# Attention: ScalarE reads six of the turned token tiles one half head later, ahead of that half head's exponentials

## The edit

Two of the four token tiles (xt 2 and 3) and all four context tiles (ct 0 to 3) are named in READ_AHEAD. ScalarE reads such a tile not behind the exponentials of the slot in which TensorE turns it, but at the head of the next slot, ahead of that slot's exponentials. The copy out of psT of the slot left is then no longer behind the read. TensorE's and VectorE's programs stay as they were.

```diff
         READ_LATER = {("q", 1): 2, ("v", 0): 1}
+
+        READ_AHEAD = (("xt", 2), ("xt", 3), ("ct", 0), ("ct", 1), ("ct", 2), ("ct", 3))
         READS = {}
...
+                def turned(slot, late):
+                    for kind, k, b in READS.get(slot, []):
+                        n = batch_of(kind, k, slot, i, prev, cur, nxt)
+                        if n is not None and ((kind, k) in READ_AHEAD) == late:
+                            job(kind, k, b, n)
+
                 for slot, h, half in slots():
+                    turned(slot - 1, True)
                     if cur:
                         exponentials(i, h, half)
-                    for kind, k, b in READS.get(slot, []):
-                        n = batch_of(kind, k, slot, i, prev, cur, nxt)
-                        if n is not None:
-                            job(kind, k, b, n)
+                    turned(slot, False)
                     if slot == WEIGHTS_AT and not cur and nxt:
```

## The program it belongs to

```python
q = split_heads(queries @ Wq + bq)          # queries = layernorm(x), 16 heads of 32
k = split_heads(keys @ Wk + bk)             # keys = values = ctx_1024
v = split_heads(values @ Wv + bv)
scores = jnp.einsum('bhqd,bhkd->bhqk', q, k) / jnp.sqrt(jnp.float32(HD))
scores = jnp.where(mask, jnp.float32(-1000000000000000.0), scores)
attn = jax.nn.softmax(scores, axis=-1)
ctx = jnp.einsum('bhqk,bhkd->bhqd', attn, v)
x = x + jnp.tanh(g_xattn[0]) * (ctx.transpose(0, 2, 1, 3).reshape(b, sq, d) @ Wo + bo)
...                                         # then a feed-forward part with chosen experts
```

## Where the time went without the edit

| | |
|---|---|
| median of 3 runs | 2863.61 us (2859.39 to 2865.98) |
| profiled execution, its own time | 2866.24 us |
| its span | 2864.7 us |
| TensorE (PE) busy | 2718.9 us, 95% |
| ScalarE (ACT) busy | 2013.9 us, 70% |
| VectorE (DVE) busy | 1780.6 us, 62% |

### One profiled run, no edit

The page is one execution under the profiler, slowest core; times in us unless marked ns, Lnnn a source line. Parts: engine busy times, 40 slices in busy tenths (PEclk is TensorE's granted clock), DMA queues, the critical chain, the costliest instruction groups (busy, mean ns, idle before and its releaser), DMA issues. The chain is left out here.

```text
span 2864.7 us, 51001 instructions
## 1 busy us (share of the span) xinstructions
PE 2718.9 (95%) x15264; PEld 2119.0 (74%) x15264; DVE 1780.6 (62%) x3832; ACT 2013.9 (70%) x3481; POOL 373.8 (13%) x487
## 2 busy tenths in 40 slices
PE   6899999999999999999999999958999999999999
PEld 5676776777767777777677776637888888888887
DVE  5566656666566565665666656547666766676664
ACT  5777878777778787877777777736555655565553
POOL 1011111111111111111111111111110011001110
PEclk9999999999999999999999999979999999999999
DMA  5233323333333233332433333323323332333231
GB/s 157 68 89 104 104 73 104 91 99 93 82 106 98 82 93 98 92 103 66 115 84 96 92 88 95 86 77 126 107 89 137 108 107 88 134 108 110 88 130 47
DMA packets 139064, 280.13 MB, mean 98 GB/s; under 512 B 37248, under 2 KB 37248, under 8 KB 138816
## 3 DMA queue, kind: packets, MB, share of 16 engines
q1 hardware_dynamic: 116688, 206.78, 24.0%
q0 software_dynamic: 22256, 72.12, 8.5%
HBM read 144.55 MB, written 33.55 MB: 62 GB/s over the span
## 5 line engine op out<-in xcount | busy, mean ns | idle before, releaser
L532 DVE CUSTOM_DVE_ANT_0 a_prob<-a_psS,a_maskb 128x512 f32<-128x512 f32 x1024 | 666.5, 689 | 684.1 <-PE a_psS L344 654.3
L465 ACT ACTIVATE a_prob<-a_prob,a_nbias 128x512 f32<-128x512 f32 x1024 | 732.0, 717 | 111.0 <-DVE a_nbias L532 96.3
L474 ACT ACTIVATE a_pT<-a_psT 128x1024 f32<-128x1024 f32 x512 | 523.4, 1022 | 113.8 <-PE a_psT L352 109.8
L352 PE MATMUL a_psT<-a_ident,a_prob 128*128 128x128 f32 x4096 | 543.1, 276 | 55.3 <-ACT a_pT L474 53.7
L352 PEld LDWEIGHTS a_psT<-a_ident,a_prob 128*128 128x128 f32 x4096 | 472.2, 142 | 135.1 <-ACT a_pT L474 72.5
L344 PE MATMUL a_psS<-a_k_stack,a_q_stack 96*128 96x512 f32 x1024 | 373.5, 443 | 20.9 <-DMA a_k_stack<-a_k_st_lo 13.0
L363 PE MATMUL a_psC<-a_pT,a_v 128*32 128x512 f32 x2048 | 234.8, 599 | 7.1 <-ACT a_pT L474 7.1
L862 PE MATMUL f_lin<-f_xnT_hi,f_w_hi 128*128 128x512 f32 x512 | 200.0, 391 | 13.3 <-DVE f_w_lo L1072 13.3
L862 PE MATMUL f_lin<-f_hT_hi,f_w_hi 128*128 128x512 f32 x512 | 204.7, 400 | 0.0
L862 PE MATMUL f_lin<-f_hT_hi,f_w_lo 128*128 128x512 f32 x512 | 200.0, 391 | 0.0
L862 PE MATMUL f_lin<-f_xnT_lo,f_w_hi 128*128 128x512 f32 x512 | 199.8, 390 | 0.0
(11 more groups left out here) (147 smaller groups left out, 4643.4 us busy)
## 6 DMA issues: line engine op xcount, KB each, us to landing
f_raw<-in_L_ffn_W SPq DMA_DIRECT2D x128, 512.0 KB, 5.7
a_q_stack<-a_q_st_hi SPq DMA_DIRECT2D x512, 64.0 KB, 2.0
a_k_stack<-a_k_st_hi SPq DMA_DIRECT2D x512, 64.0 KB, 2.0
a_tile<-in_x POOLq DMA_DIRECT2D x96, 256.0 KB, 4.2
a_tile<-in_ctx POOLq DMA_DIRECT2D x64, 256.0 KB, 2.9
a_q_stack<-a_q_st_lo SPq DMA_DIRECT2D x256, 64.0 KB, 2.0
a_k_stack<-a_k_st_lo SPq DMA_DIRECT2D x256, 64.0 KB, 2.0
f_base<-x SPq DMA_DIRECT2D x16, 1024.0 KB, 5.6
```

The costliest lines, as they stand in the source:

```text
L352: mm = nc.tensor.transpose(psT[:, qt % 2, kt * P:(kt + 1) * P], prob[:, qt, kt * P:(kt + 1) * P], ident[:])
L465: nc.scalar.activation(prob[:, qt], prob[:, qt], ACT.Exp, bias=nbias[:, h % 2, qt:qt + 1], scale=-1.0, accum_out=rsum[:, qt, h:h + 1]).the ...
L474: nc.scalar.activation(out, psT[:].rearrange("p q (k c) -> p q k c", k=TT), ACT.Copy).then_inc(t_evac, 1)
L532: nc.vector.tensor_tensor_reduce(prob[:, qt], psS[:, qt % 2], maskb[:, qt], -SCALE, 3e38, ALU.add, ALU.min, nbias[:, h % 2, qt:qt + 1]).th ...
```

## Timing with the edit

New time over old: 1.0035, so close to no change.

The changed kernel takes 2871.72 us (median of 14 runs, 2866.18 to 2875.69) against 2861.61 us before (14 runs in the same comparison): ratio 1.0035, 95% interval [1.0023, 1.0047]. It is slower by 10 us. The prediction had given its largest chance, 0.63, to the same time.

What follows compares the result with a forecast made beforehand. It took ScalarE to bound half heads 21 to 26, then head 12's stack DMA: 0.96 us sooner becomes 0.96 us more waiting, near 0, with 2 us allowed as net gain; 2861.5 us predicted, range 2851 to 2872.

Steps and rivals of the forecast that it cites:

- its largest chance, 0.63, to the same time: Whole kernel: chances of 0.22 faster, 0.63 the same and 0.15 slower, around 2861.5 us.
- ScalarE sets the pace in the half heads (slots) 21 to 23, and the transposes of slot 23 could start 0.96 us sooner.: Half heads 21 to 26: TensorE waits for ScalarE's PSUM emptying; the transposes at 696.86 can start some 0.96 us sooner.
- That becomes 0.96 us more of waiting for the DMA.: Scores at 698.64: they already wait 0.69 us for head 12's last stack piece; 0.96 us more waiting, sum near 0.
- The transfer hangs on the last key product, which the change doesn't move, and 0.1 us a batch is gained.: Head 12's stack DMA: the key product's read does not move; net gain allowed 0.1 us in 16 batches, 2 us.
- The joined idle time may hold the clock down, 0.8 us more in each of 15 batches, 2875.6 us.: Joined idle before 698.64: granted clock held down longer, 0.8 us in 15 batches, 12 us, 2875.6 us; slower given 0.15.
- the rival: Joined idle before 698.64 holds the clock down longer: 12 us more, 2875.6 us; slower given 0.15.
- The mean clock of 0.81: Stretch of the joined idle before 698.64: granted clock put at 0.81, possibly held down for longer.
- The later reads of the third and fourth context tiles cost little.: Third and fourth context reads stand before exponentials; little cost, as the transposes needing them follow a product of some 3 us.
- the exponential said to come 0.5 us later: Exponential at 711.18, behind a later context read: about 0.5 us later, at little cost.
- a zero gain for the likeliest case: Whole kernel: earlier transposes become DMA waiting, sum near 0; the same time given 0.63.

## Afterwards

### Why the prediction was wrong

The main cause of the 10 us (2861.61 to 2871.72 us): ScalarE's earlier emptying of PSUM lets TensorE go on sooner, but only into a wait for a DMA, the stack of q and k pieces of head 12, which doesn't come sooner. TensorE then stands longer in one stretch ahead of slot 24, and runs more of slots 24 and 25 at the low clock. The waits for that DMA went from 13.0 to 30.8 us, those for ScalarE from 53.7 to only 41.9. That idle time brings the low clock is shown: with it partly filled by useless transposes the changed kernel took 2851.5 us and the kernel before 2845.3, both at 2.72 us for slot 24 in all 14 middle batches. How much of the 10 us is clock is an estimate: by the relation of time and granted clock in 37 runs of the kernel before, 8 of the 11.5 us between the means of the runs (0.9846 before, 0.9815 after); in the profiles, 0.40 of the 0.64 us that a batch loses; and filling the idle time in both kernels took away 4 of the 10 us. The rest, some 3 to 4 us (14 batches of 0.25), is that the scores of slot 24 start later than before (7.37 instead of 7.12 us after those of slot 22).

- *ScalarE sets the pace in the half heads (slots) 21 to 23, and the transposes of slot 23 could start 0.96 us sooner.* Right: in the batch at 700 us of the trace they started 4.28 us after the scores of slot 22 instead of 5.24, and the scores of slot 23 came 0.48 us sooner (2.32 instead of 2.80 us, mean of 14 batches).
- *That becomes 0.96 us more of waiting for the DMA.* Right in kind, and nearly in size: the wait in the same batch went from 0.69 to 1.76 us, and over the kernel it grew by 1.1 us in each of 16. It meant that there was nothing to gain.
- *The transfer hangs on the last key product, which the change doesn't move, and 0.1 us a batch is gained.* This step failed. The transfers were issued at the same moments as before (the last one 3.3 us after the scores of slot 22 in both), but the scores that need the data came later, 7.37 against 7.12 us: 0.25 us lost a batch instead of 0.1 gained. What lies in their time is GpSimd's loads of x, 256 KB each, the second of which is now issued 4.1 us after the scores of slot 22 instead of 4.6 (mean of 14 batches), as TensorE turns the context tile that frees its place sooner. In the three profiled kernels with that sooner load and none held (the changed one, the one with only the first three reads moved, and the changed one with the idle time filled) the scores of slot 24 came after 7.37, 7.23 and 7.28 us; in the three with the load at its old place (the kernel before, without and with its idle time filled, and the one with only the last three reads moved) after 7.12, 7.12 and 7.13. With both such loads held until slot 24 the scores came after 6.15 us and the changed kernel took 2835.5 us. So the two loads together lengthen the transfer by about a microsecond; that the half microsecond of the second one makes the 0.25 us fits all six kernels, but it wasn't moved alone. The Trainium skill, DMA: Bandwidth & Descriptors, section on queues, rings and completion order, says that each DMA engine takes the queues that have work in turns, packet by packet. The run with held loads fits this without showing the turns themselves: in one batch the DMA share was 0.83 in the 4 us ahead of slot 24 with the loads there, and 0.66 with them out of the way.
- *The joined idle time may hold the clock down, 0.8 us more in each of 15 batches, 2875.6 us.* This was put down as the rival and left out of the sum, at nothing; it is the larger part of what happened, and leaving it out is the step that cost the most. The mean clock of 0.81 had been read as that of the stretch ahead of the wait's end; in the trace it is 1.00 up to there and 0.60 in slot 24 behind it. The low clock cost 0.40 us a batch in slots 24 and 25 in the profiles. Of the 4 us ahead of slot 24 in one batch, TensorE had been busy for 2.03 and is now busy for 1.44; which of the batches gets the low stretch does not follow from that figure alone (1.45 us busy and full clock behind it in batch 3 of the kernel before). In the profiles 11 batches of 14 had the low clock in slot 24 before, 13 after, in two of them (and in batch 0) over the whole slot: 5.14 us instead of 2.72. That idle time is the cause was tried: with nine useless transposes put into the idle time of slot 23, and the DMA wait still there, slot 24 took 2.72 us in all 14 batches and the changed kernel 2851.5 us: 20 us less for more work. The Trainium skill, TensorE: Matmul & The Clock Gate, section on oscillation in real kernels, tells of the same pattern: a wait for a DMA in each round of a loop throttles the engine anew in each round. The trace agrees in this: the low stretch comes behind the same wait, batch after batch (4 to 14 of the kernel before). The wait alone does not bring it: in the run with the added transposes it was still 1.17 us in one batch, with the full clock behind it.
- *The later reads of the third and fourth context tiles cost little.* Right as far as steps go: those of slots 26 to 31 are the same to 0.02 us, the exponential said to come 0.5 us later comes 0.3 us later (1.68 instead of 1.36 us after the scores of slot 26), and with only the first three reads moved the kernel took 2872.2 us, all of the loss. With only the last three moved it took 2866.2 us, 1.002 of before [1.0003, 1.0036], at a mean clock of 0.9831 against 0.9848 of the kernel before beside it; its profile, of its fastest run, shows no step that is longer, and why its clock is lower stays open.

The range, 2851 to 2872 us, held the time by 0.3 us at its upper end, which is luck more than foresight. The error was in the centre: it took a zero gain for the likeliest case, where the trace showed a clock that already fell behind this very wait in 11 of 14 batches. What depended on it was larger than the change's own terms.

### What to carry to other kernels

Before you take away a wait, look for what the engine meets next. If that is a transfer which the change doesn't bring forward, the gain is zero at best, and the idle time, now in one piece, can cost clock; a low granted clock behind that wait in the trace of before is the sign to price it into the centre, not into the rival. Look too at what the sooner engine releases: a large load that starts earlier can fall on the small transfer that is waited for. Here the loads were the lever: held back to slot 24, they gave 0.9% of the time before in either kernel, and the order of ScalarE's reads nothing.

### What the runs showed of the hardware

- A granted clock of half speed came behind idle time in pieces of at most 1.3 us (kernel before: waits of 0.38, 1.28 and 0.69 us in one batch). In 11 of the 14 middle batches it fell at the same place, slot 24, and cost 1.6 us each time (4.32 against 2.72 us for slot 24).
- In the profile of the kernel before, low stretches came in a series: batches 1 to 3 had no low stretch in slot 24 and batches 4 to 14 each had one. The batches with one repeated every 115.8 to 116.4 us; those without took 113 to 115 us. The same kernel's runs spread from 2848.8 to 2871.0 us, and their time follows their mean clock (0.980 to 0.990).
- The scores that wait for six 64 KB transfers between SBUF tiles came 1.2 us later when two loads of 256 KB from HBM ran beside the transfers (7.37 against 6.15 us from the scores of slot 22 to those of slot 24, changed kernel).
